# Four heads' exponentials straight from PSUM, one small projection in another bank, and other orders of work in a fused attention and Mamba kernel

## The edit

1. Heads 12 to 15 (the third score group): VectorE no longer subtracts. It takes the negated largest score, and ScalarE runs four activations, one per head of 77 keys, straight from PSUM with that bias, each with an accumulated sum. VectorE's sum runs over 12 heads in place of 16, and one small operation is added, as the negated maxima need a comparison of their own.
2. dt's projection goes to bank 5, beside the columns of attention's sums, and no longer waits for the score bank, the decays and the sum of y.
3. GpSimd: x_dt stands ahead of y0_scale, and x2_scale ahead of x_tail.
4. TensorE: mix stands ahead of turn_xn in `steps` and in the first of the last iterations (9), and project_in ahead of turn_u. The lists of ScalarE and VectorE keep their order; ScalarE's has u_move ahead of conv_in_x, u_square and gate_tanh.

```diff
@@ -216,7 +216,7 @@
         part1 = sb("part1", [MB_ROWS, 2])
         bc_part = sb("bc_part", [P, JC + 1 - JB, P])
         st = sb("st", [P, 16])
-        mx0, sm0 = sb("mx0", [P, H0]), sb("sm0", [P, H0])
+        mx0, sm0 = sb("mx0", [P, H0]), sb("sm0", [P, 2, H0])
         mx1, sm1 = sb("mx1", [P, H1]), sb("sm1", [P, H1])
         dts = sb("dts", [P, 6, HM])
         dt_a = sb("dt_a", [P, 2, 2, HM])
@@ -256,7 +256,7 @@
         acc, hn_ps, u_ps = ps[5][:, 0:D], ps[5], ps[5]
         x_ps, z_ps, inter_ps = ps[6], ps[7], ps[7]
         y_ps, proj = ps[2], ps[3][:, 0:D]
-        dt_ps = ps[2][:, 256:256 + HM]
+        dt_ps = ps[5][:, D:D + HM]
         cs_ps = ps[2][:, 0:2 * HM]
         g_ps = ps[2][:, P:2 * P]
 
@@ -542,7 +542,7 @@
             for j in range(JX):
                 pool.tensor_scalar(skip[:, j, :], ident[:, :], dk[:, j:j + 1], None, ALU.mult).then_inc(skip_ready, 1)
             steps = [(h_scale, 2), (state_tail, 4), (halo, 2), (residual, 1), (seg_in, 3),
-                     (u_scale, 4), (conv_bc, 2), (x_weight, 3), (y0_scale, 1), (x_dt, 3), (x_tail, 3), (x2_scale, 4)]
+                     (u_scale, 4), (conv_bc, 2), (x_weight, 3), (x_dt, 3), (y0_scale, 1), (x2_scale, 4), (x_tail, 3)]
             last_steps = [(h_scale, 2), (state_tail, 4), (halo, 2), (seg_in, 3), (conv_bc, 2), (u_scale, 4), (x_dt, 3),
                           (x2_scale, 4), (x_tail, 3)]
             whole_only, carried_only = {x_dt, seg_in, u_scale, x2_scale}, {x_tail, state_tail}
@@ -651,7 +651,13 @@
 
             def s0_exps_rest(t):
                 exps(G0[1], 1, sc0[:, t % 2, :], s0_sub, t + 1)
-                exps(G0[2], 2, sc0[:, t % 2, :], s0_sub, t + 1).then_inc(s0_exp, 1)
+                act.wait_ge(s0_max[2], t + 1)
+                act.wait_ge(p0_turned[2], max(t - 1, 0))
+                for hd in range(*G0[2]):
+                    at = (hd - G0[2][0]) * SK
+                    e = act.activation(sc0[:, t % 2, hd * SK:(hd + 1) * SK], ps[2][:, at:at + SK], ACT.Exp,
+                                       bias=mx0[:, hd:hd + 1], accum_out=sm0[:, t % 2, hd:hd + 1])
+                e.then_inc(s0_exp, 1)
 
             def u_square(t):
                 act.wait_ge(yg_ready, full(t + 1))
@@ -863,7 +869,11 @@
                 s0_shift((0,), t)
 
             def s0_shift_rest(t):
-                s0_shift((1, 2), t)
+                s0_shift((1,), t)
+                h0, h1 = G0[2]
+                dve.wait_ge(s0_ready[2], t + 1)
+                dve.tensor_reduce(mx0[:, h0:h1], ps[2][:, 0:(h1 - h0) * SK].rearrange("p (h k) -> p h k", k=SK),
+                                  axis=AX_X, op=ALU.max, negate=True).then_inc(s0_max[2], 1)
 
             def from_state(t):
 
@@ -881,16 +891,19 @@
             def s0_sums(t):
                 dve.wait_ge(s0_prob, t)
                 dve.wait_ge(s0_exp, t + 1)
-                dve.reduce_sum(sm0[:, :], sc0[:, t % 2, :].rearrange("p (h k) -> p h k", k=SK), AX_X).then_inc(s0_sum, 1)
+                hs = G0[1][1]
+                dve.reduce_sum(sm0[:, t % 2, 0:hs], sc0[:, t % 2, 0:hs * SK].rearrange("p (h k) -> p h k", k=SK), AX_X).then_inc(s0_sum, 1)
                 dve.wait_ge(s0_sum, t + 1)
-                dve.scalar_tensor_tensor(sm0[:, :], mx0[:, :], ALL_MASKED, sm0[:, :], ALU.is_gt, ALU.mult).then_inc(s0_fix, 1)
-                dve.wait_ge(s0_fix, t + 1)
-                dve.reciprocal(sm0[:, :], sm0[:, :]).then_inc(s0_rec, 1)
+                sm = sm0[:, t % 2, :]
+                dve.scalar_tensor_tensor(sm[:, 0:hs], mx0[:, 0:hs], ALL_MASKED, sm[:, 0:hs], ALU.is_gt, ALU.mult).then_inc(s0_fix, 1)
+                dve.scalar_tensor_tensor(sm[:, hs:], mx0[:, hs:], -ALL_MASKED, sm[:, hs:], ALU.is_lt, ALU.mult).then_inc(s0_fix, 1)
+                dve.wait_ge(s0_fix, 2 * t + 2)
+                dve.reciprocal(sm, sm).then_inc(s0_rec, 1)
 
             def s0_norm(t):
                 dve.wait_ge(s0_rec, t + 1)
                 s = sc0[:, t % 2, :].rearrange("p (h k) -> p h k", k=SK)
-                dve.tensor_tensor(s, s, sm0[:, :].unsqueeze(2).to_broadcast([P, H0, SK]), ALU.mult).then_inc(s0_prob, 1)
+                dve.tensor_tensor(s, s, sm0[:, t % 2, :].unsqueeze(2).to_broadcast([P, H0, SK]), ALU.mult).then_inc(s0_prob, 1)
 
             def gate(t):
                 of_t = y[:, t - PRE, :]
@@ -1154,7 +1167,7 @@
                 pe.wait_ge(ld_xT, (t + 1) * 16)
                 for g, (h0, h1) in enumerate(G0):
                     w = (h1 - h0) * SK
-                    pe.wait_ge(s0_sub[g], t)
+                    pe.wait_ge(s0_sub[g] if g < 2 else s0_exp, t)
                     if g == 2 and t > 3:
                         pe.wait_ge(cs_exp, t - 3)
                         pe.wait_ge(gm_ready, full(t - 3))
@@ -1182,6 +1195,7 @@
 
             def turn_hn(t):
                 pe.wait_ge(hn_ready, t + 1)
+                pe.wait_ge(dt_step, max(2 * t - 1, 0))
                 pe.wait_ge(uT_ready, JX * full(t - 2))
                 for k in range(KD):
                     m = pe.transpose(hn_ps[:, k * P:(k + 1) * P], hn[:, k * P:(k + 1) * P], ident[:, :])
@@ -1223,17 +1237,14 @@
                     m.then_inc(z_done, 1)
 
             def project_dt(t):
-                pe.wait_ge(s0_sub[2], upto(t + 3))
-                if t > 1:
-                    pe.wait_ge(cs_exp, t - 1)
-                    pe.wait_ge(gm_ready, full(t - 1))
-                pe.wait_ge(y_sum, full(t - 1))
+                pe.wait_ge(hnT_ready, t + 1)
                 for k in range(KD):
                     m = pe.matmul(dt_ps, hnT[:, k, :], w_in[:, k, DPROJ - HM:], start=(k == 0), stop=(k == KD - 1))
                 m.then_inc(dt_done, 1)
 
             def attend0(t):
                 pe.wait_ge(y0_ready, t)
+                pe.wait_ge(dt_step, max(2 * t - 1, 0))
                 pe.wait_ge(hnT_ready, t)
                 pe.wait_ge(uT_ready, JX * full(t - 2))
                 products(KT0, vo0, 0, p0_moved, t + 1)
@@ -1274,7 +1285,7 @@
 
                 dt_a_t = dt_a[:, t % 2, 1, :]
                 pe.wait_ge(a_ready, t + 1)
-                pe.wait_ge(dt_step, 2 * upto(t + 2))
+                pe.wait_ge(s0_exp, upto(t + 4))
                 pe.wait_ge(cs_exp, t)
                 pe.wait_ge(gm_ready, full(t))
                 pe.wait_ge(y_sum, full(t))
@@ -1324,6 +1335,7 @@
 
             def turn_u(t):
                 pe.wait_ge(yg_ready, full(t + 1))
+                pe.wait_ge(dt_step, 2 * upto(t + 3) - 1)
                 pe.wait_ge(y0_ready, upto(t + 3))
                 pe.wait_ge(hnT_ready, upto(t + 3))
                 pe.wait_ge(o_ready, full(t - 1))
@@ -1368,8 +1380,8 @@
                 products(KT1, vo1, 0, p1_moved, full(t + 1))
                 products(KT1, vo1, 1, p1_moved, full(t + 1)).then_inc(o1_done, 1)
 
-            steps = [(turn_xn, 5), (mix, 4), (late_fill_first, 0), (scores0, 0), (turn_probs0, 1), (late_fill_second, 0), (turn_hn, 2), (add_state, 4),
-                     (project_bc, 2), (project_dt, 2), (turn_u, 4), (project_in, 2), (attend0, 1), (turn_x, 3), (decays, 3), (turn_b, 3),
+            steps = [(mix, 4), (turn_xn, 5), (late_fill_first, 0), (scores0, 0), (turn_probs0, 1), (late_fill_second, 0), (turn_hn, 2), (add_state, 4),
+                     (project_bc, 2), (project_dt, 2), (project_in, 2), (turn_u, 4), (attend0, 1), (turn_x, 3), (decays, 3), (turn_b, 3),
                      (project_out, 4), (decays_between, 3), (inherit, 3)]
             whole_only = {inherit, turn_xn, mix, scores1, turn_u, decays_between, project_out, turn_probs1, attend1}
             early = steps.index((scores0, 0)) + 1
@@ -1423,7 +1435,8 @@
             last_steps = [(turn_xn, 5), (mix, 4), (turn_hn, 2), (add_state, 4), (project_bc, 2), (project_dt, 2),
                           (project_in, 2), (scores1, 5), (turn_u, 4), (turn_x, 3), (decays, 3), (turn_b, 3),
                           (project_out, 4), (decays_between, 3), (turn_probs1, 5), (inherit, 3), (attend1, 5)]
-            run_steps(LAST[:-2], last_steps, whole_only, carried_only)
+            run_steps(LAST[:1], [(mix, 4), (turn_xn, 5)] + last_steps[2:], whole_only, carried_only)
+            run_steps(LAST[1:-2], last_steps, whole_only, carried_only)
 
             run_steps(LAST[-2:-1], last_steps[:-1], whole_only, carried_only)
             run_steps(LAST[-1:], [(turn_xn, 5), (attend1, 6), (scores1, 5), (turn_probs1, 5), (attend1, 5)], whole_only, carried_only)
```

## The computation

```
h   = layernorm(x + attention0(x, ctx))      # 16 heads, 77 keys, masked softmax
u   = rms(h) @ in_proj -> z, xBC, dt         # dt: 8 columns, one per Mamba head
xBC = silu(conv4(xBC)); y = ssm(xBC, softplus(dt + bias))
x2  = h + rms(y * silu(z)) @ out_proj
out = x2 + attention1(layernorm(x2), ctx)    # 8 heads, 77 keys
```

## Baseline

| | |
|---|---|
| time, median of 3 runs | 267.36 us |
| profiled execution | 264.25 us, span of its slowest core 262.5 us |
| spans of the 8 cores | 254.9 to 262.5 us |
| busy: TensorE, VectorE | 233.3 us (89%), 196.5 us (75%) |
| busy: ScalarE, GpSimd | 119.4 us (45%), 100.9 us (38%) |
| chain that ended last, by engine | TensorE 12%, VectorE 9%, ScalarE 2% |

### Profiler output for the unedited kernel

The page is one execution under the profiler, slowest core; times in us unless marked ns, Lnnn a source line. Parts: engine busy times, 40 slices in busy tenths (PEclk is TensorE's granted clock), DMA queues, the critical chain, the costliest instruction groups (busy, mean ns, idle before and its releaser), DMA issues. The chain is left out here.

```text
span 262.5 us, 3885 instructions; the slowest of 8 cores (254.9 to 262.5 us)
## 1 busy us (share of the span) xinstructions
PE 233.3 (89%) x1197; PEld 178.8 (68%) x1197; DVE 196.5 (75%) x498; ACT 119.4 (45%) x335; POOL 100.9 (38%) x168
## 2 busy tenths in 40 slices
PE   8989499998978989999799699699859979799994
PEld 6986397667747758678477478287647758567773
DVE  5469272667978989899799789886985789965460
ACT  0084021326449556665584574437340663452511
POOL 8200062032524245245445455592691537121100
PEclk9999869999999999999999979999986999999999
DMA  5879810101010010010100000000000000000000
GB/s 133 255 233 298 235 54 0 44 0 43 2 41 0 1 43 2 0 44 0 35 9 0 22 0 0 20 2 1 0 0 2 1 0 4 20 0 21 0 22 20
DMA packets 10676, 10.56 MB, mean 40 GB/s; under 512 B 1824, under 2 KB 10016, under 8 KB 10656
## 3 DMA queue, kind: packets, MB, share of 16 engines
q1 hardware_dynamic: 10368, 10.27, 13.7%
q10 hardware_dynamic: 288, 0.05, 0.1%
HBM read 9.79 MB, written 0.52 MB: 39 GB/s over the span
## 5 line engine op out<-in xcount | busy, mean ns | idle before, releaser
L1179 PE MATMUL ps<-vo,pT 128*128 128x256 f32 (+1 forms) x200 | 46.8, 381 | 1.0 <-ACT pT L569 1.0
L1179 PEld LDWEIGHTS ps<-vo,pT 128*128 128x128 f32 (+1 forms) x200 | 36.7, 190 | 8.2 <-issue 4.0
L953 DVE SCALAR_TENSOR_TENSOR xbc<-raw,cols,xbc 128x128 f32<-128x128 f32 x96 | 39.7, 428 | 1.1 <-ACT xbc L672 1.1
L1162 PE MATMUL ps<-qk,xT 128*128 128x462 f32 (+1 forms) x96 | 37.1, 508 | 0.6 <-DVE qk L1002 0.6
L1162 PEld LDWEIGHTS ps<-qk,xT 128*128 128x128 f32 x96 | 18.1, 190 | 13.6 <-issue 11.0
L1200 PEld LDWEIGHTS ps<-hnT,w_in 128*128 128x128 f32 x180 | 22.2, 196 | 7.4 <-issue 4.5
L563 ACT ACTIVATE sc<-sc 128x462 f32<-128x462 f32 (+1 forms) x32 | 16.4, 528 | 23.5 <-DVE sc L778 23.2
L447 POOL TENSOR_SCALAR st<-st 128x1 f32<-128x1 f32 x24 | 5.6, 233 | 55.6 <-ACT junk L606 24.5
L1200 PE MATMUL ps<-hnT,w_in 128*128 128x128 f32 x180 | 24.1, 284 | 2.3 <-ACT qk L705 2.0
L519 POOL TENSOR_TENSOR bc_part<-raw,cols 128x128 f32<-128x128 f32 (+1 forms) x24 | 13.4, 559 | 22.5 <-ACT xbc L672 21.2
L522 POOL TENSOR_TENSOR xbc<-xbc,bc_part 128x128 f32<-128x128 f32 (+1 forms) x24 | 19.8, 823 | 1.9
(11 more groups left out here) (176 smaller groups left out, 478.8 us busy)
## 6 DMA issues: line engine op xcount, KB each, us to landing
w_in<-in_in_proj SPq DMA_DIRECT2D x1, 1288.0 KB, 15.4
wk<-in_Wk SPq DMA_DIRECT2D x4, 256.0 KB, 5.4
wqT<-in_WqT SPq DMA_DIRECT2D x2, 512.0 KB, 8.5
xT<-in_xT SPq DMA_DIRECT2D x8, 128.0 KB, 2.2
wv<-in_Wv SPq DMA_DIRECT2D x1, 1024.0 KB, 13.5
wo<-in_Wo SPq DMA_DIRECT2D x1, 1024.0 KB, 16.8
xb<-in_x SPq DMA_DIRECT2D x8, 128.0 KB, 2.3
w_out<-in_out_proj SPq DMA_DIRECT2D x1, 512.0 KB, 14.9
```

The source lines that it names most:

```text
L953: i = dve.scalar_tensor_tensor(x, raw[:, j, k - 1:k - 1 + P], cw[:, j, k - 1:k], x, ALU.mult, ALU.add)
L1162: pe.matmul(ps[g][:, 0:w], xT[:, k, :], qk0[:, k, h0 * SK:h0 * SK + w], start=(k == 0), stop=False)
L1179: m = pe.matmul(acc, pT[0:rows, k, :], vo[0:rows, k * D:(k + 1) * D], start=(k == 0), stop=(k == len(kts) - 1))
```

## Measured

Change in run time: +1.4%.

The changed kernel took 270.15 us (median of 5 runs, 267.77 to 274.10), the kernel before beside it 266.05 us (5 runs, 264.87 to 267.99). The ratio is 1.0138, with a 95% interval of 1.0077 to 1.0199: slower by 1.4%, some 3.7 us. The ratios here leave out the runs that were disturbed, and the medians do not, so that the two can differ by up to about 1%.

The account below looks back on a forecast made before the run. VectorE, with hardly a gap, was taken to bound iterations 2 to 6. Gains of 0.5 us there and about 1.2 us in iterations 8 and 9 took 267.4 to 265.8 us, range 262.3 to 269.0.

Parts of the forecast that it names:

- the 0.48 us turn into a wait there: Iterations 2 to 6, VectorE: the saved 0.48 us subtraction becomes a wait, as dt's step still starts when TensorE has projected dt.
- I expect about nothing per iteration, perhaps 0.5 us in all: Iterations 2 to 6: net gain of the third score group's new exponentials, about nothing per iteration, perhaps 0.5 us in all.
- the forecast of 1.5: ScalarE, iterations 2 to 6: four small accumulating activations take an estimated 1.5 us in place of one of 0.46 us.
- this push onto VectorE's next step: Iterations 2 to 6: ScalarE's four activations push dt's exponential back by about 1 us, onto VectorE's next step.
- about 2.8 us later: Iteration 8: turn_u behind project_in makes ScalarE, with u_move first, start conv_in_x about 2.8 us later; VectorE's convolution follows.
- I count 4 us back: Iteration 9: mix directly behind its factors, and x2's power 1.7 us earlier, give 4 us back.
- the wait for x2's norm: Iteration 9, TensorE: mix no longer waits for x2's norm; before, TensorE idled 2.42 us ahead of turn_xn.
- the case named for a slower kernel: dt's exponential 0.4 us late in six iterations, iteration 9 gaining only 2 us against 2.8 lost: 270.5 us.

## Looking back

### Why the prediction was wrong

The kernel was forecast at 265.8 us, 1.6 us faster than 267.4, with 269.0 as the upper bound; it took 270.15 us, 1.4% slower than the kernel before. In all that follows, times of parts are read between marks on VectorE, its adds of attention 0's output, one in each iteration. They are medians of the 8 cores where nothing else is said. **The main cause of the slower kernel is an order that was changed on one engine and not on the engine that follows it.** TensorE turns u behind project_in in iteration 8. ScalarE's list still has the move of the turned u ahead of the copy of project_in's result, so the copy, VectorE's convolution and all behind it wait: VectorE's first step of the convolution waited 4.49 us. With turn_u alone put back ahead of project_in, the stretch from the first add to the end took 207.62 us in place of 211.16 (before the change: 208.98). With TensorE's new order kept and u_move put behind the copy on ScalarE, it took 207.81 us.

**The forecast had counted most of that cost; what it missed lay mainly elsewhere.** It missed by 3.8 us of this stretch. The steps that failed are these: the exponentials, taken as a gain of 0.5 us, cost 1.1; the new place of x_dt, a product of GpSimd, not in the sum at all, cost 1.3; and the late turn_u, taken at 2.8 us, cost 3.5, as it also took away part of what iteration 9 gained.

From the first add of VectorE to the end, the cost and the gains in us, each from one kernel to the next as the parts were put back in turn:

| part | forecast | measured, medians | means |
|---|---|---|---|
| iteration 9's order, x2's power earlier, dt's bank | -4 | -3.8 (208.98 to 205.19) | -3.9 |
| x_dt earlier on GpSimd | not counted | +1.3 (to 206.48), 0.7 of it in iteration 7 | +1.8 |
| heads 12 to 15's exponentials | -0.5 | +1.1 (to 207.62) | +1.2 |
| turn_u behind project_in | +2.8 | +3.5 (to 211.16) | +3.9 |
| sum | -1.7, given as -1.6 | +2.2 | +3.0 |

Each kernel has one profile, and a row is unsure by about 1 us, as one iteration (4) varies between 17.5 and 19.8 us from core to core in the same kernel. The signs do not hang on it. Iterations 5 and 6, which hardly vary, took 0.12 and 0.42 us more in all four kernels with the new exponentials than in the four without. Iteration 7 took 20.84 us or more on every core of the six kernels with x_dt early, and 20.80 or less on every core of the two without.

Step by step:

- *"the 0.48 us turn into a wait there"*, for the subtraction that VectorE saves: right. In iteration 5 dt's step came 1.69 us after the start of the group's maximum before, and 1.63 us after it now, behind a new wait of 0.57 us for TensorE.
- *"I expect about nothing per iteration, perhaps 0.5 us in all"* gained from the exponentials: wrong, and with x_dt one of the two largest parts of the miss. ScalarE's four activations, about 0.3 us apart, took 1.2 us in place of 0.46, near the forecast of 1.5. That pushed dt's exponential back by 0.45 us, not 1. The forecast named this push onto VectorE's next step and still gave it no cost. In iteration 6 it has one: that step waits 0.50 us for the exponential and did not wait before, and the iteration took 20.12 us in place of 19.70. In iteration 5 VectorE is still busy then, and the cost (0.12 us) comes later, by a way that the forecast left out. GpSimd's part of the convolution starts behind ScalarE as well. Its last step ended 7.84 us after the start of the group's maximum in place of 7.38, and so two steps of VectorE's convolution took 0.48 and 0.55 us, where before one took 0.54 and the next 0.34. Iterations 2 to 6 took 0.12 to 0.42 us more each. With the exponentials put back alone, they took 91.16 us in place of 92.91 (before: 91.47).
- *x_dt's new place on GpSimd* was not in the sum at all. It moves a 1.1 us instruction into VectorE's convolution, where one small VectorE instruction took 1.00 us in place of 0.16. In x_dt's old place x_tail now runs for 1.04 us. There VectorE's norm of attention's output took 1.19 us beside x_dt and takes 1.18 beside x_tail, so nothing was gained there. Iteration 7 was 0.85 us longer, and with x_dt put back beside the other two it took 20.45 us (before 20.56). The same move also cost time in iteration 8: a product of VectorE that had started 0.1 us ahead of one of GpSimd on all 8 cores now started behind it on three of the 8 cores, took 2.31 us in place of 0.69, and these cores took 25.92 us in place of 24.63. With x_dt put back it was ahead on all 8. The Trainium skill, page "SBUF — State Buffer", section "SBUF: two separate sides", says that a VectorE instruction with two inputs in SBUF contends with a GpSimd instruction that reads SBUF, and that whichever starts second waits for the whole of the other. The trace agrees in iteration 7: GpSimd's x_dt started at 168.26 us and ended at 169.45, and VectorE's instruction, with two SBUF inputs, is recorded from 168.47 to 169.47.
- *"about 2.8 us later"* for the convolution of iteration 8: right in mechanism, and near in size for the iteration itself, which took 24.63 us on five cores (25.92 on the other three) in place of 21.90. With turn_u put back alone it took 22.71 us and not 21.90, in part because turn_u, ahead of project_in, has to wait until VectorE has read dt from the bank that they now share (0.45 us). The term was still too small, as it stopped at the iteration's end. TensorE then idled 3.04 us in place of 1.96 ahead of iteration 9's state read and mix, and its granted clock was 0.68 of full speed over them, where with turn_u put back it was 1.00, the level of 2.4 GHz. From the start of the one to the end of the other they took 5.4 us in place of 3.7, and the stretch behind iteration 8 33.66 us in place of 32.16.
- *"I count 4 us back"* for iteration 9: right in size (32.16 us with turn_u put back, in place of 36.25), and wrong beside the late turn_u: only 2.6 us were left, by the clock as above. The forecast gave the wait for x2's norm as the reason and did not name the clock, and the clock is most of it, as far as one core shows. In the kernel before, it was 0.55 over turn_xn and mix, whose second part took 3.51 us, and with turn_u put back that part took 1.90. With mix behind turn_xn again and all else changed, one core on which that part took 1.90 us had 32.40 us for this stretch, and five on which it took 3.51 had 35.6. So the size came out right in part by luck.
- The other side was seen: the case named for a slower kernel, both terms going wrong, gave 270.5 us, near the 270.15 measured. Of its two terms, dt's exponential 0.4 us late in each iteration came true in size and reached VectorE in iteration 6, and of iteration 9's gain 2.6 us were left where it said 2. A kernel slower by over 1% had a chance of 0.19, and the range ended below that case.

What stays open: the stretch from the first add on accounts for +2.2 us by the medians and +3.0 by the means, and the ratio of the whole for 3.7 us (2.0 to 5.3 by its interval). The first add comes between 47.8 and 55.8 us from core to core in both kernels, and one profile of each does not tell whether the rest lies there. The same spread blurs the whole times of the variants, which are those of the slowest core. With turn_u put back, the kernel was 0.9% slower than the kernel before by its ratio, and its stretch 1.4 us shorter; by the median of the 8 cores' spans, over the runs that the ratio uses, it took 257.5 us against 258.5, which agrees with the stretch.

### What to carry to other kernels

A step moved on one engine drags along whatever stands behind its consumer in that consumer's own list, so move both or neither; the check is to walk the list of the engine that waits, and not the one that was edited. Work taken from a busy engine counts only if the next thing it does isn't waiting for a third engine already, and the engine that takes the work over pays for it at once. When an instruction of GpSimd is moved, look at what VectorE does in the time that it moves to, and at pairs of instructions of the two whose starts lie within 0.1 us, as their order can turn.

### What the runs showed of the hardware that was not expected

- An activation over 128x77 with an accumulated sum cost 0.30 us from one to the next (0.31 us, with the read of the accumulator of 0.19 us mostly beside the following one), and four of them 1.2 us, against 0.46 us for one exponential over all 308 elements.
- An idle time that was 1.1 us longer cost TensorE 1.7 us more in the instructions behind it, as the granted clock over them was 0.68 and not 1.00. In the kernel before it was 0.55 over turn_xn and mix. The longer idle times ahead (3.04 us, and 2.42 us behind only 1.1 us of work) went with the lower level of 1.2 GHz for part of what followed, the shorter ones (1.96, 1.18 and 0.88 us) with the full clock, on all cores but one: in the kernel with exponentials and turn_u put back, one core idled 1.95 us and then took 1.78, 1.92 and 2.10 us for the three instruction groups that took 1.10, 1.05 and 1.90 on the other seven. So the length of the idle time alone does not settle it. What the same instructions cost went with the granted clock: mix's second part took 3.51, 2.15 or 1.90 us.
- A start 0.2 us earlier or later decided 1.6 us of an instruction and 1.3 us of the iteration. VectorE's product over 128x512 took 0.69 us when it started 0.07 us ahead of GpSimd's product over 128x1024 (which then took 2.37 us in place of 1.89), and 2.31 us when it started 0.13 us behind it. Both orders occurred within one run of the changed kernel, on different cores.
